# Counting a graph's edges: ten ranges of 128 targets with one-hot rows over all sources, in place of twenty ranges of 64 targets by two source halves

## The chip, the cores and the metric

The kernel runs on one core of one Trainium2 chip. The metric is the device time of one execution in microseconds; the median of the runs is what is compared. Engines are named as in the profile: PE is TensorE's matmul, PEld its weight load, DVE is VectorE, ACT is ScalarE, POOL is GpSimd, and SP is the engine whose queue issues most of the transfers.

## What is computed

The reference is one graph layer on 1250 nodes of 512 features and 41250 edges, sorted by their target:

```
xn = _layernorm(x, axis=-1)
x = x + gnn(xn, edge_index, ...) + mix(xn[None], ...)[0]
x = x + ffn(_layernorm(x, axis=-1)[None], ...)[0]
```

`gnn` is attention over the edges: for every edge a score `q[dst] . k[src]`, a softmax over the edges of one target, and the weighted sum of `v[src]`. `mix` is a linear attention, and `ffn` a mixture of 32 experts with two chosen for each node.

The kernel doesn't walk the edges in `gnn`. It makes the dense table of 1250 targets by 1250 sources that says how many edges lead from a source to a target, and does dense attention with the counts as multipliers. Making that table is the stage that is changed.

## The kernel before, in words

`gps_layer` runs its stages one after the other, each in a block of its own: norm, mix, count, fold, attend, join, experts, combine. A stage starts when all engines have ended the one before.

**Codes (`Edges`, in the norm stage).** The edges lie as 110 blocks (`NEB`) of 375 (`EB`), and a block as three steps (`SUB`) of 125 edges, one on each partition. `make_codes` makes two numbers for each edge. `upper` is 1 where the source is 625 (`SIDE`) or more; the column number is the source less 625 times `upper`, and the code is twice the target plus `upper`. So each target has two codes, one for each half of the sources. `make_spans` finds, for each of 20 ranges of 64 targets (`WIN`, `NW`), the first and the last block that holds one of its targets; it makes the number of blocks even (`SETS` is 2) and at least four. The spans are loaded into registers when a range begins, so that the loops run only over the blocks of that range.

**Counting (`stage_count`).** For one block, DVE makes two things. `dst_hot` (L424) is one operation over 128 codes by three steps: 1 where the edge's code is that of the column. `src_hot` (L426) is one row of 625 for each step: 1 where the edge's column number is that of the column. PE then multiplies, for each step, `dst_hot` of 125 edges by 128 codes with `src_hot` of 125 edges by 625 columns, as two matmuls of 313 and 312 columns (`HALVES`, L456) into two banks of `acc`; sums build up over all the blocks of a range. Both tiles have two buffers (`ring`), and DVE may begin a block when PE has read the one before the last (`hot_used`). PE waits for each `src_hot` row (`hot_ready`).

Each engine walks the ranges in `windows`: two blocks written out, then the load of the next range's span, then a loop over the rest. When a range ends, PE multiplies zeros into both banks to close the sums (L464), ACT copies them out as 16-bit integers (L439), and SP stores them in `counts_dram` (L395).

POOL fills `dst_no`, the code numbers that `dst_hot` is compared with, one iota of 384 numbers for each range (L403), range after range from the start of the stage; DVE waits at each range for its own. Behind the last iota it clears `zero_rows`, and then SP issues a transfer of 6 MB that clears `slots_in` (L390). SP's first work in the stage is to load the fold stage's weights.

Of the kernel before, what the change touches and what calls it, by code (L numbers as in the profile page):

```python
# [15 lines left out]
ALU = mybir.AluOpType  # L16
# [3 lines left out]
P = 128  # L20
# [12 lines left out]
EB = 375  # L33
NEB = EDGES // EB
SUB = EB // TOK
STEPS = NEB * SUB
WIN = 64
SIDES = 2
SIDE = N // SIDES
NW = 20  # L40
SETS = 2
MID = SIDES * N // 2
EPS = 1e-5
# [87 lines left out]
class Edges:  # L131


    def __init__(self, b, src, dst):
# [3 lines left out]
        self.side_no = b.sb("g_side_no", [TOK, SIDE], F16)  # L138
        self.span_row = b.sb("g_span_row", [1, 2 * NW], I32)

    def open(self, tmp):
        self.raw = tmp.sb("g_raw", [NEB, 2, EB], I32)
        self.row = tmp.sb("g_row", [NEB, 2, EB])
        self.upper = tmp.sb("g_upper", [NEB, EB])
        self.code_row = tmp.sb("g_code_row", [NEB, 2, EB])
        self.reach = tmp.sb("g_reach", [NEB, 2])
        self.block_no = tmp.sb("g_block_no", [NW, NEB])
        self.window = tmp.sb("g_window", [NW, 2])
        self.over = tmp.sb("g_over", [NW, 2, NEB])
        self.at = tmp.sb("g_at", [NW, 2, NEB])  # L150
        self.span = tmp.sb("g_span", [NW, 2])
        self.blocks = tmp.sb("g_blocks", [NW, 2])
        self.span_int = tmp.sb("g_span_int", [NW, 2], I32)
        self.turn_bank = [tmp.ps(f"g_turn{w}", [P, 512]) for w in range(2)]
        self.reach_bank = tmp.ps("g_reach_bank", [P, 512])
        self.loaded = tmp.sem("g_loaded")
        self.iota_ready = tmp.sem("g_iota_ready")
        self.step = tmp.sem("g_step")
        self.reach_ready = tmp.sem("g_reach_ready")
        self.code_ready = tmp.sem("g_code_ready")  # L160
        self.turned = tmp.sem("g_turned")
        self.reach_spread = tmp.sem("g_reach_spread")
        self.span_ready = tmp.sem("g_span_ready")
        self.span_loaded = tmp.sem("g_span_loaded")
        self.links = 0
# [10 lines left out]
    def make_iotas(self, pool):  # L176
        pool.iota(self.window[:, :], [[WIN - 1, 2]], base=0, channel_multiplier=WIN,
                  allow_small_or_imprecise_dtypes=True).then_inc(self.iota_ready, 1)
        pool.iota(self.block_no[:, :], [[1, NEB]], base=0, channel_multiplier=0,
                  allow_small_or_imprecise_dtypes=True).then_inc(self.iota_ready, 1)  # L180
        pool.iota(self.side_no[:, :], [[1, SIDE]], base=0, channel_multiplier=0,
                  allow_small_or_imprecise_dtypes=True).then_inc(self.iota_ready, 1)

    def make_codes(self, dve):

        dve.wait_ge(self.loaded, 32)
        self.link(dve, dve.tensor_copy(self.row[:, :, :], self.raw[:, :, :]))
        dve.tensor_reduce(self.reach[:, 0:1], self.row[:, 1, :], AX.X, ALU.min).then_inc(self.reach_ready, 1)
        dve.tensor_reduce(self.reach[:, 1:2], self.row[:, 1, :], AX.X, ALU.max).then_inc(self.reach_ready, 1)
        self.link(dve, dve.tensor_scalar(self.upper[:, :], self.row[:, 0, :], float(SIDE), None, ALU.is_ge))  # L190
        dve.scalar_tensor_tensor(self.code_row[:, 0, :], self.upper[:, :], -float(SIDE), self.row[:, 0, :],
                                 ALU.mult, ALU.add).then_inc(self.code_ready, 1)
        dve.scalar_tensor_tensor(self.code_row[:, 1, :], self.row[:, 1, :], float(SIDES), self.upper[:, :],
                                 ALU.mult, ALU.add).then_inc(self.code_ready, 1)

    def turn(self, pe, ident):
        pe.wait_ge(self.reach_ready, 2)
# [144 lines left out]
def stage_count(nc, edges, counts, fold_inputs, slots_in):  # L342


    HALVES = (slice(0, 313), slice(313, SIDE))
    with ExitStack() as ctx:
        b = Buffers(nc, ctx)
        src_hot = b.sb("c_src_hot", [TOK, SETS, SUB, SIDE], BF16)
# [2 lines left out]
        zeros = b.sb("c_zeros", [TOK, 512], BF16)  # L351
        count_out = [b.sb(f"c_count_out{i}", [P, SIDE], U16) for i in range(2)]
        zero_rows = b.sb("c_zero_rows", [CAP, D])
        acc = [b.ps(f"c_acc{i}", [P, 2, 512]) for i in range(2)]
        consts = b.sem("c_consts")
        dst_no_ready = b.sem("c_dst_no_ready")
        hot_ready = b.sem("c_hot_ready")
# [29 lines left out]
        def _(sp):  # L387
# [3 lines left out]
                         zero_rows[:, :].unsqueeze(1).to_broadcast([CAP, EXPERTS, D])).then_inc(cleared, 16)  # L391
            flat = counts.rearrange("n (s c) -> (n s) c", s=SIDES)
            for w in range(NW):
# [39 lines left out]
        def _(act):  # L433
            for w in range(NW):
                act.wait_ge(counted, w + 1)
                if w >= 2:
                    act.wait_ge(stored[w % 2], 16 * (w // 2))
                for i, cols in enumerate(HALVES):
                    ins = act.activation(count_out[w % 2][:, cols], acc[w % 2][:, i, 0:cols.stop - cols.start], ACT.Copy)  # L439
# [3 lines left out]
        def _(pe):  # L443
# [8 lines left out]
            def add(w, r, ring, opens):  # L452
                for k in range(SUB):
                    pe.wait_ge(hot_ready, serial)
                    for i, cols in enumerate(HALVES):
                        ins = pe.matmul(acc[w % 2][:, i, 0:cols.stop - cols.start], dst_hot[:, ring, :, k],  # L456
# [4 lines left out]
            def end(w):  # L461
                for i, cols in enumerate(HALVES):
                    n = cols.stop - cols.start
                    ins = pe.matmul(acc[w % 2][:, i, 0:n], zeros[:, 0:P], zeros[:, 0:n], start=False, stop=True)  # L464
                ins.then_inc(counted, 1)
# [1782 lines left out]
def gps_layer(nc, x, src, dst, gnn, mix, ffn, out):  # L2248

    counts = nc.dram_tensor("counts_dram", (NW * WIN, N), U16, kind="Internal").ap()  # L2250
    hidden = nc.dram_tensor("hidden_dram", (N, D), F32, kind="Internal").ap()
# [5 lines left out]
    with ExitStack() as ctx:  # L2257
# [3 lines left out]
        with ExitStack() as nodes:  # L2261
            b_nodes = Buffers(nc, nodes)
            xnT = [b_nodes.sb(f"xnT_{k}", [P, DC, NS], F32R) for k in ("hi", "lo")]
            mixed_norm = b_nodes.sb("mixed_norm", [TOK, 2, NT])
            graph = nodes.enter_context(ExitStack())
            edges = Edges(Buffers(nc, graph, "right"), src, dst)
            with ExitStack() as rows:
                xrow = Buffers(nc, rows).sb("xrow", [TOK, NT, D])
                stage_norm(nc, x, edges, ident, xnT[0], xnT[1], xrow)
                stage_mix(nc, xrow, ident, mix["w_qkv"], mix["w_out"], mix["norm_gamma"], mixed, mixed_norm)  # L2270
            fold_bias = b_nodes.sb("fold_bias", [P, HEADS, DC])
            row_shift = b_nodes.sb("row_shift", [TOK, NT, HEADS])
            value_bias = b_nodes.sb("value_bias", [TOK, HEADS, D])
            Buffers.reset(nc)
            folded = FoldedWeights(nc, b_nodes)
            with ExitStack() as weights:
                fold_inputs = FoldInputs(Buffers(nc, weights), gnn, folded)
                stage_count(nc, edges, counts, fold_inputs, slots_in)
                graph.close()
                stage_fold(nc, fold_inputs, folded, ident, xnT, fold_bias, row_shift, value_bias, hidden)  # L2280
            stage_attend(nc, xnT, counts, folded, fold_bias, row_shift, value_bias, ident, hidden, hidden_stats, x,
                         mixed, mixed_norm, mix["out_gamma"], gnn["beta"], base)
# [31 lines left out]
```

## Time and profile before

| | us |
|---|---|
| median of three runs | 1976.64 |
| lowest and highest run | 1974.12, 1980.75 |
| the profiled execution | 1973.11 |
| its span, first to last instruction | 1971.4 |
| counting: first operation of DVE to fold's first matmul | 232.2 to 451.2 |

The profile is of one execution. Times in it are counted from the start of its span. Busy time of PE is modelled from pipelined matmuls; the distance between the starts of matmuls that follow each other tells more than the duration of one. A granted clock of 1.00 is 2.4 GHz, of 0.50 is 1.2 GHz.

### The profile page before, as it was taken

How to read it: one execution, taken by the hardware profiler on the slowest of the kernel's cores; microseconds unless marked ns; L12 is line 12 of the kernel's file. 1: busy time of each engine (PE TensorE's matmuls, PEld its weight loads, DVE VectorE, ACT ScalarE, POOL GpSimd, SP SyncE). 2: the span in 40 equal slices, each digit the busy share in tenths (PEclk: the TensorE clock that was granted, in tenths of full speed). 3: DMA queues.
4: the chain of work that ended last, by engine and by line, in shares of the span. 5: the costliest groups of instructions: out<-in, count | busy, mean ns of one | idle time of the engine just before them, and what ended most of it. 6: DMA issues, size and time to landing. Idle time of an engine off the chain costs nothing. (4 is left out here: it accounts for less than half of the span.)

```text
span 1971.4 us, 25945 instructions
## 1 busy us (share of the span) xinstructions
PE 1650.9 (84%) x9079; PEld 1351.2 (69%) x9079; DVE 1072.6 (54%) x2175; ACT 464.5 (24%) x812; POOL 162.6 (8%) x153
## 2 busy tenths in 40 slices
PE   2889558888999889999999999999999404599993
PEld 2777323336888679897898888988988404488871
DVE  7425689995554246455454554554545443265655
ACT  1422100003332022112122221131212101255540
POOL 0000340000000034410000000000000002200005
PEclk9899869997999999999999999999999756699995
DMA  2100440003542143222011201111111171699975
GB/s 101 43 1 22 132 159 20 17 17 125 181 160 100 57 118 90 87 70 71 28 55 40 83 27 37 56 49 55 46 36 52 49 235 49 200 359 358 342 260 158
DMA packets 106221, 204.24 MB, mean 104 GB/s; under 512 B 11221, under 2 KB 14037, under 8 KB 106171
## 3 DMA queue, kind: packets, MB, share of 16 engines
q1 hardware_dynamic: 76401, 149.50, 22.7%
q10 hardware_dynamic: 18250, 35.62, 5.2%
q0 software_dynamic: 11520, 18.48, 3.5%
q8 instruction: 27, 0.44, 0.1%
q14 instruction: 23, 0.19, 0.0%
HBM read 153.51 MB, written 50.03 MB: 103 GB/s over the span
## 5 line engine op out<-in xcount | busy, mean ns | idle before, releaser
L456 PE MATMUL c_acc<-c_src_hot,c_dst_hot 125*128 125x313 bf16 x852 | 150.7, 314 | 68.1 <-DVE c_src_hot L426 63.5
L456 PEld LDWEIGHTS c_acc<-c_src_hot,c_dst_hot 125*128 125x128 bf16 x852 | 63.9, 107 | 155.2 <-DVE c_src_hot L426 138.3
L426 DVE TENSOR_SCALAR c_src_hot<-g_side_no,g_col 125x625 bf16<-125x625 f16 x426 | 166.1, 449 | 0.1
L1051 ACT ACTIVATE a_score<-a_score,a_shift 125x1254 f32<-125x1254 f32 x40 | 53.8, 1345 | 348.3 <-DVE a_shift L1129 348.3
L2150 PEld LDWEIGHTS e_mid_bank<-e_rows_t,e_weights 128*128 128x128 f32 x1024 | 121.0, 194 | 3.7 <-ACT e_rows_t L2042 0.2
L2150 PE MATMUL e_mid_bank<-e_rows_t,e_weights 128*128 128x98 f32 x1024 | 120.7, 277 | 0.0
L2097 DVE TENSOR_TENSOR e_down_lo<-e_weights,e_down_hi 128x512 fp32r<-128x512 f32 x128 | 79.9, 687 | 66.6 <-ACT e_down_hi L2055 66.6
L1201 PE MATMUL a_bank_c<-xnT_hi,a_query_w_hi 128*128 (+1 forms) x336 | 98.7, 294 | 8.6 <-DVE a_query_w_lo L1095 8.6
L1201 PE MATMUL a_bank_c<-xnT_lo,a_query_w_hi 128*128 (+1 forms) x336 | 96.5, 287 | 0.0
L1201 PE MATMUL a_bank_c<-xnT_hi,a_query_w_lo 128*128 (+1 forms) x336 | 96.2, 286 | 0.0
L2055 ACT ACTIVATE e_down_hi<-e_weights 128x512 fp32r<-128x512 f32 x128 | 70.1, 618 | 55.5 <-PEq L2166 32.1
L1166 DVE SCALAR_TENSOR_TENSOR a_hold<-a_bank_b,a_inv_den,a_hold 125x512 f32<-125x512 f32 x20 | 15.0, 751 | 123.2 <-PE a_bank_b L1238 123.2
L1238 PE MATMUL a_bank_a<-a_value_hi,a_prob_t_hi 125*125 125x512 f32 x200 | 80.4, 402 | 0.0
L1238 PE MATMUL a_bank_b<-a_value_lo,a_prob_t_hi 125*125 125x512 f32 x200 | 79.2, 396 | 0.0
L1238 PE MATMUL a_bank_b<-a_value_hi,a_prob_t_hi 125*125 125x512 f32 x200 | 79.0, 395 | 0.0
L1238 PE MATMUL a_bank_a<-a_value_hi,a_prob_t_lo 125*125 125x512 f32 x200 | 78.9, 395 | 0.0
L1238 PE MATMUL a_bank_a<-a_value_lo,a_prob_t_hi 125*125 125x512 f32 x200 | 78.9, 395 | 0.0
L1238 PE MATMUL a_bank_b<-a_value_hi,a_prob_t_lo 125*125 125x512 f32 x200 | 78.8, 394 | 0.0
L1123 DVE SCALAR_TENSOR_TENSOR a_score<-a_no_edge,row_shift,a_bank_a 125x1254 f32<-125x1254 bf16 x20 | 30.4, 1521 | 80.3 <-PE a_bank_a L1224 80.3
L1201 PEld LDWEIGHTS a_bank_c<-xnT_hi,a_query_w_hi 128*128 128x128 f32 x336 | 67.0, 199 | 9.0 <-DVE a_query_w_lo L1095 9.0
L1134 DVE SCALAR_TENSOR_TENSOR a_score<-a_count,a_score 125x1254 f32<-125x1254 uint16 x40 | 61.0, 1524 | 19.9 <-ACT a_score L1051 19.8
L1965 PE MATMUL j_bank<-ident,xn 125*128 125x125 f32 x40 | 7.2, 361 | 74.2 <-DVE xn L1888 74.2
(401 smaller groups left out, 3895.9 us busy)
## 6 DMA issues: line engine op xcount, KB each, us to landing
e_weights<-in_L_ffn_W SPq DMA_DIRECT2D x64, 1024.0 KB, 14.5
a_count<-counts_dram SPq DMA_DIRECT2D x40, 305.2 KB
a_hold<-hidden_dram ACTq DMA_DIRECT2D x20, 500.0 KB
hidden_dram<-a_hold ACTq DMA_DIRECT2D x20, 500.0 KB
slots_in_dram<-c_zero_rows SPq DMA_DIRECT2D x1, 6272.0 KB
e_rows<-slots_in_dram SPq DMA_DIRECT2D x32, 196.0 KB
slots_out_dram<-e_out ACTq DMA_DIRECT2D x32, 196.0 KB
query_fold<-query_fold_dram SPq DMA_DIRECT2D x5, 1024.0 KB
```

The costliest lines, as they stand in the source:

```text
L426: dve.tensor_scalar(src_hot[:, ring, k, :], edges.side_no[:, :], edges.col[:, bass.ds(r * SUB + k, 1)], None, ALU.is_equal).then_inc(hot_r ...
L456: ins = pe.matmul(acc[w % 2][:, i, 0:cols.stop - cols.start], dst_hot[:, ring, :, k], src_hot[:, ring, k, cols], start=opens and k == 0, s ...
L1051: act.activation(score[t][:, :], score[t][:, :], ACT.Exp, bias=shift[:, t:t + 1], scale=SCALE).then_inc(exp_done, 1)
L1123: dve.scalar_tensor_tensor(score[t][:, :].rearrange("p (b n) -> p b n", b=NB), no_edge[:, :].rearrange("p (b n) -> p b n", b=NB), row_shif ...
L1134: dve.scalar_tensor_tensor(score[t][:, :], count[t][:, :], 1.0, score[t][:, :], ALU.mult, ALU.mult, accum_out=den[:, t:t + 1]).then_inc(we ...
L1166: dve.scalar_tensor_tensor(hold[:, t, :], bank[0:TOK, 0, :], inv_den[:, t:t + 1], hold[:, t, :], ALU.mult, ALU.add).then_inc(added, 1)
L1201: ins = pe.matmul(half(bank_c, m), query_w[x][:, c, P * m:P * (m + 1)], xnT[y][:, c, bass.ds(g * GRP, GRP)], start=(c == 0 and n == 0), st ...
L1238: ins = pe.matmul(banks[t][0:TOK, 0, :], prob_t[x][:, s, TOK * t:TOK * (t + 1)], value[y][:, s, :], start=(s == 0 and n == 0), stop=(s == ...
L1965: ins = pe.transpose(bank[u % 4][:, TOK * i:TOK * (i + 1)], xn2[:, t, P * c:P * (c + 1)], ident[0:TOK, 0:TOK])
L2055: act.activation(down_t[k % 2][0][:, c, :], down[k][:, c, :], ACT.Copy).then_inc(down_hi, 1)
L2097: ins = dve.tensor_tensor(down_t[k % 2][1][:, c, :], down[k][:, c, :], down_t[k % 2][0][:, c, :].bitcast(F32), ALU.subtract)
L2150: ins = pe.matmul(mid_bank[k % 2][:, CAP * h:CAP * (h + 1)], up[k][:, c, P * h:P * (h + 1)], rows_t[k % 2][:, c, :], start=(c == 0), stop= ...
```

## The change

The counting goes by ten ranges of 128 targets, and a row covers all 1250 sources. There is one code for each target, so the 128 rows of a range's table are 128 targets, where before they were 64 targets twice. `upper` and the arithmetic with it are gone: both numbers of an edge are copied as they are. A `src_hot` row has 1250 columns, and PE multiplies it in three matmuls of 418, 418 and 414 columns into three banks, with three closing matmuls and three copies on ACT. The iotas are ten, and a store moves 128 rows of 1250 counts.

```diff
-WIN = 64
-SIDES = 2
+WIN = 128
+SIDES = 1
 SIDE = N // SIDES
-NW = 20
+NW = 10
...
-        self.link(dve, dve.tensor_scalar(self.upper[:, :], self.row[:, 0, :], float(SIDE), None, ALU.is_ge))
-        dve.scalar_tensor_tensor(self.code_row[:, 0, :], self.upper[:, :], -float(SIDE), self.row[:, 0, :],
-                                 ALU.mult, ALU.add).then_inc(self.code_ready, 1)
-        dve.scalar_tensor_tensor(self.code_row[:, 1, :], self.row[:, 1, :], float(SIDES), self.upper[:, :],
-                                 ALU.mult, ALU.add).then_inc(self.code_ready, 1)
+        dve.tensor_copy(self.code_row[:, :, :], self.row[:, :, :]).then_inc(self.code_ready, 2)
...
-    HALVES = (slice(0, 313), slice(313, SIDE))
+    HALVES = (slice(0, 418), slice(418, 836), slice(836, SIDE))
...
-        acc = [b.ps(f"c_acc{i}", [P, 2, 512]) for i in range(2)]
+        acc = [b.ps(f"c_acc{i}", [P, len(HALVES), 512]) for i in range(2)]
```

## Rows read from the trace of the kernel before

**Rows 1.** The page's 40 slices: busy tenths, and the granted clock in tenths.

```profile
DVE  7425689995554246455454554554545443265655
PEclk9899869997999999999999999999999756699995
```

**Rows 2.** Groups by line, 229 to 449 us: busy us, mean ns, idle before.

```profile
L426 DVE TENSOR_SCALAR c_src_hot<-g_side_no,g_col 125x625 bf16<-125x625 f16 x426 | 166.1, 449 | 0.1
L456 PEld LDWEIGHTS c_acc<-c_src_hot,c_dst_hot 125*128 125x128 bf16 x852 | 63.9, 107 | 155.2 <-DVE c_src_hot L426 138.3 <-issue 5.5
L424 DVE TENSOR_TENSOR c_dst_hot<-c_dst_no,g_code 125x384 bf16<-125x384 f16 x142 | 59.8, 421 | 15.8 <-PE c_acc L456 8.9 <-POOL c_dst_no L403 4.8 <-issue 1.9
```

**Rows 3.** DVE in order of time: start, length to the last one's end, what.

```profile
238.29 0.41 DVE L424 TENSOR_TENSOR c_dst_hot<-c_dst_no,g_code 125x384 bf16<-125x384 f16 x1
238.62 5.42 DVE L426 TENSOR_SCALAR c_src_hot<-g_side_no,g_col 125x625 bf16<-125x625 f16 x3
243.97 0.41 DVE L424 TENSOR_TENSOR c_dst_hot<-c_dst_no,g_code 125x384 bf16<-125x384 f16 x1
...
300.05 0.43 DVE L424 TENSOR_TENSOR c_dst_hot<-c_dst_no,g_code 125x384 bf16<-125x384 f16 x1
300.39 0.97 DVE L426 TENSOR_SCALAR c_src_hot<-g_side_no,g_col 125x625 bf16<-125x625 f16 x3
301.26 0.43 DVE L424 TENSOR_TENSOR c_dst_hot<-c_dst_no,g_code 125x384 bf16<-125x384 f16 x1
...
433.33 0.42 DVE L424 TENSOR_TENSOR c_dst_hot<-c_dst_no,g_code 125x384 bf16<-125x384 f16 x1
...
434.93 0.42 DVE L424 TENSOR_TENSOR c_dst_hot<-c_dst_no,g_code 125x384 bf16<-125x384 f16 x1 [0.29 <-PE c_acc L456]
```

**Rows 4.** PE in order of time, at the starts of two ranges.

```profile
302.14 0.97 PE L456 MATMUL c_acc<-c_src_hot,c_dst_hot 125*128 125x313 bf16 x6
...
432.56 0.43 PE L464 MATMUL c_acc<-c_zeros 125*128 125x313 bf16 x2
...
436.23 2.96 PE L456 MATMUL c_acc<-c_src_hot,c_dst_hot 125*128 125x313 bf16 x18 [1.09 <-DVE c_src_hot L426]
```

**Rows 5.** POOL in order of time.

```profile
232.46 35.98 POOL L403 IOTA c_dst_no<- 125x384 f16 x19
```

**Rows 6.** Stretches: from:to, length, PE busy (instructions), granted clock, DMA share, GB/s.

```profile
268.00:272.00 4.00, 2.86 (x13) 0.50 0.48 162
...
286.00:290.00 4.00, 3.74 (x16) 0.57 0.89 291
290.00:447.00 157.00, 126.86 (x773) 1.00 0.07 22
```

**Rows 7.** All engines in order of time, from counting to fold.

```profile
447.52 0.43 PE L464 MATMUL c_acc<-c_zeros 125*128 125x313 bf16 x2
447.98 0.76 ACT L439 ACTIVATE c_count_out<-c_acc 128x313 uint16<-128x313 f32 x2 [4.09 <-PE c_acc L464]
...
451.21 0.28 PE L793 MATMUL f_bias_bank<-ident,f_bias_in 32*128 32x32 f32 x1 [3.27 <-PEq L346]
```

**Rows 8.** Single lines: duration ns lowest/median/highest, first and last start.

```profile
L456 PE MATMUL c_acc<-c_src_hot,c_dst_hot x852: 293/298/468, 234.7 to 447.4; 125*128 125x313 bf16 x86, 125*128 125x312 bf16 x85
L426 DVE TENSOR_SCALAR c_src_hot<-g_side_no,g_col x426: 367/381/2119, 232.5 to 446.8; 125x625 bf16<-125x625 f16 x142
```

**Rows 9.** DVE lines of other stages: groups (busy, mean ns) and durations (lowest/median/highest).

```profile
L1143 DVE TENSOR_TENSOR a_prob_t_lo<-a_bank_b,a_prob_t_hi 125x1000 fp32r<-125x1000 f32 x20 | 24.0, 1200 | 5.2 <-ACT a_prob_t_hi L1057 5.2
L1143 DVE TENSOR_TENSOR a_prob_t_lo<-a_bank_a,a_prob_t_hi 125x250 fp32r<-125x250 f32 x20 | 8.2, 408 | 0.0
L1118 DVE TENSOR_SCALAR a_no_edge<-a_count x40: 472/479/1516, 733.1 to 1525.3; 125x1254 bf16<-125x1254 uint16 x40
L1123 DVE SCALAR_TENSOR_TENSOR a_score<-a_no_edge,row_shift,a_bank_b x20: 1521/1522/1522, 746.8 to 1528.7; 125x1254 f32<-125x1254 bf16 x20
L1134 DVE SCALAR_TENSOR_TENSOR a_score<-a_count,a_score x40: 1466/1466/2410, 744.0 to 1533.3; 125x1254 f32<-125x1254 uint16 x40
```

**Rows 10.** DVE in order of time, in the norm stage.

```profile
9.40 0.55 DVE L191 SCALAR_TENSOR_TENSOR g_code_row<-g_upper,g_row 110x375 f32<-110x375 f32 x1
...
12.57 1.29 DVE L302 BATCH_NORM_STATS2 n_stats<-xrow 125x6 f32<-125x512 f32 x2 [0.97 <-DMA xrow<-in_x]
```

More of the change, by code:

```diff
@@ L143, in open @@
         self.row = tmp.sb("g_row", [NEB, 2, EB])
-        self.upper = tmp.sb("g_upper", [NEB, EB])
         self.code_row = tmp.sb("g_code_row", [NEB, 2, EB])
```

## The prediction

> **What bounds the kernel now.** I went from the whole to the one stage that the change touches. The slices of the page [rows 1] put the counting stage in the fifth to tenth of 40 slices, and show VectorE (DVE) at 9 there while TensorE's granted clock dips. The groups of 229 to 449 us [rows 2] name the work: 426 one-hot rows over 625 sources (L426), 142 one-hot target blocks (L424), 852 matmuls (L456); a block is one L424 and three L426. The next view is order in time. In the steady part a block starts every 1.21 us (300.05 to 301.26), and its last row ends as the next block begins, so DVE never rests [rows 3]; TensorE (PE) does six matmuls in 0.97 us when their data lies ready [rows 4], and else waits for DVE. DVE is the bound, PE at 80% of the pace is close behind.
>
> Two stretches are slower. From 232 to 268 us a block takes 5.67 us (238.29 to 243.97): each L426 lasts until one of GpSimd's 20 target-number iotas is over, 19 of which run back to back in 35.98 us [rows 3, 5]. And once per range, where the engines load the next range's block numbers, DVE's pitch is 1.60 instead of 1.21 (433.33 to 434.93), while PE restarts 0.6 us after its data is ready (436.23; the block that starts at 434.93 has its first row at about 435.65) [rows 3, 4].
>
> From 290 to 447 us PE's granted clock is 1.00 (2.4 GHz); from 268 to 272 it is 0.50 (1.2 GHz), and it is 0.57 in 286 to 290, behind a PE gap of 2.7 us at a range's start, with the DMA queues 0.89 busy [rows 6]. The fold stage's first matmul stands at 451.21, 3.7 us behind the last count matmuls [rows 7]: the stage is serial with what follows, so each microsecond here is one in the total.
>
> **What changes, and what each part costs.**
>
> *Number of blocks.* The sorted target list fixes it: 41250 edges are 110 blocks of 375. Each range boundary falls inside a block that is then counted twice: 110 + 19 = 129 blocks before, and 13 of the 20 ranges have an odd number and are rounded up, so 142 [rows 2]. With ten ranges: 110 + 9 = 119; three are odd, so 122 blocks, 366 rows. 14% fewer blocks, but each row is twice as wide.
>
> *A row of 1250.* Not in the trace. A 625 row takes 381 ns (median) and the next starts 0.29 us later: three in 0.97 us, so (0.97 - 0.38)/2 [rows 3, 8]. Unpacked VectorE work costs (1200 - 408)/750 = 1.06 ns an element [rows 9]; 625 elements in a pitch of 290 ns is under half of that, so the row is already packed four to a tick, 0.264 ns an element, 165 ns for the extra 625. Duration about 546 ns, pitch 0.455 us. The nearest row of that width is L1118, 1254 elements of 16 bits in 479 ns [rows 9]; it has no per-partition operand. The wide L1123, which has one, takes 1522 ns against 1466 of L1134, which has none [rows 9]: 56 ns, and 479 + 56 = 535 confirms the size. Bounds for the pitch: 0.39 (479 less the 0.09 by which rows overlap) and 0.46. I take 0.455: same line, same operands. L424 keeps its 384 elements, 0.34 us from its start to the first row [rows 3]. A DVE block is then 0.34 + 3 x 0.455 = 1.70 us.
>
> The Trainium skill (VectorE: DVE Perf Modes, on the TRN2 errata) states 58 cycles of 0.96 GHz plus the elements over the packing factor for a VectorE operation, and advises larger tiles because the fixed part is paid per instruction. By it a row of 625 would take, as an estimate, 0.22 us, less than the 0.29 that the trace shows between starts, so the fixed part is larger here; a row of 1250 would take 0.39, and the block 1.50 us.
>
> *PE.* Three matmuls of 418 columns per row in place of two of 313. Six of 313 take 0.97 us, one alone 0.298, so (0.97 - 0.30)/5 = 0.134 between starts [rows 4, 8]; 418 columns give 0.178, a row 0.535, a block 1.60 us at 2.4 GHz. PE rises from 0.80 us of 1.21 to 1.60 of 1.70. Per range come three closing matmuls, 0.53 us (now two in 0.43 us [rows 4]), and the late restart. In a range of 12 blocks DVE needs 12 x 1.70 + 0.39 = 20.8 us, PE 19.2 + 0.53 + 0.6 to 1.3 = 20.3 to 21.0. The two-block ring lets PE lag about 0.9 us before DVE waits. I charge 0.3 us per range for that (between 0 and 1.2).
>
> *GpSimd.* Ten iotas instead of 20. Nine follow the first, so nine rows (three blocks) run at one per iota in place of nineteen. Free pace begins at 232.2 + 6.1 + 2 x 5.67 = 249.6 us, where the seventh block now starts at 266.6 and is free at 269.6. That is the gain of the change. A wider row could stretch each iota by its 0.165 us, 1.5 us in all; I take 0.
>
> *Off the path.* In the norm stage L190 to L193 (three small operations) become one copy; the statistics after them wait 0.97 us for x's DMA [rows 10], which hides this, and costs at most 1 us either way if it didn't. Evictions (L439) stay hidden but for the last. The zero fill of slots_in waits for the last iota and starts near 250 instead of 269 us; it only meets the loads that are already landing. The counts land in the same layout.
>
> *Sum, from the first block.* 249.6; then 118 pitches of 1.70 = 200.6; nine ranges' register loads at 0.39 = 3.5; PE's share 9 x 0.3 = 2.7; the start at 1.2 GHz, where a PE block costs 3 x 3 x 0.348 = 3.1 us, until the clock rises (now it reads 0.50 up to 272, and full blocks had come since 269.6 [rows 3, 6]): 3 (0 to 8); one long range start under the zero fill: 2 (0 to 4). The last block starts at 461.4 us, against 445.9 now. Behind it: the rows end 0.5 later, PE's last row and three closings 0.5 later, three evictions of 418 and a double store instead of two of 313 about 1.3 later [rows 7]: 2.3. Fold starts 17.8 us later. The profiled execution took 1973.1 us, so 1990.9; it lies 3.5 us below the median of 1976.64, and the forecast for a median is 1994.
>
> **The rivals.**
>
> 1. *PE-bound, not slower.* If the pitch of a wide row is 0.39 us, the fixed part being better hidden in long rows, DVE's block is 1.51 and PE decides at 1.60. Then 119 blocks x 1.60 = 190.4 plus 9 x 0.53 for closings is 195.2, and with 3 for the cold clock and 2.3 at the end the stage ends 4 to 5 us later: about 1981, within 0.3%. If the cold start is hidden too, 1977. It decides as soon as the pitch is under 0.42. For it: L1118's 479 ns. Against: L1118 lacks the operand. The skill's rule above gives the same 1981; the trace disagrees with it at 625. A chance of 0.12. To be clearly faster PE would have to run without a gap: 357 rows x 0.521 = 186 us behind 249.6, ended at 436 plus closings, still only 4 us sooner than now. 0.02.
>
> 2. *The clock.* PE now has a gap at each range's start, and more work behind it. If the clock fell to 1.2 GHz at each, as in 286 to 290, 4 us at 0.57 lose 1.7 us of PE's time, nine times 15 us, which DVE no longer hides: about 2010, more if it stays down longer. Against: through 290 to 447 us the clock held 1.00 with one such gap of about 1.1 us in each range [rows 4, 6]. 0.09.
>
> 3. *The wide row is not packed by four.* At two to a tick a row costs 0.33 us more; 357 x 0.33 is 118 us: about 2112. L1118 speaks against it [rows 9]. 0.02.
>
> **How the numbers follow.** Forecast 0.75: slower by 0.9%, 1986 to 2009 by the ends given above (PE's share 0 to 11, cold start 0 to 8, fill 0 to 4). Rival 1 0.14, clock 0.09, unpacked 0.02. The range 1980 to 2010 leaves out about 2 in 10. A measurement of this kernel tells some 0.3% from no change, 6 us: slower means above 1982.6. Chances: faster 0.02, same 0.12, slower 0.86.
>
> **What would show it.** 366 L426 rows at a median near 545 ns, 1098 matmuls, ten iotas; free pace from about 250 us; a steady block pitch of 1.70 us on DVE with PE's waits for DVE nearly gone; nine long pitches near 2.1; the first fold matmul near 469 us, and everything behind it moved by the same amount. A pitch near 1.60 with DVE waiting for PE would be rival 1; a granted clock under 1.00 beyond 290 us rival 2; a row near 0.88 us rival 3. A first fold matmul at or before 451 us would make the prediction wrong.

## The result, and the profile after

The changed kernel takes 1993.12 us (median of six runs, 1987.85 to 2001.77) against 1975.38 us (six runs of the kernel before): a ratio of 1.0095, with a 95% interval of 1.007 to 1.012. It is slower by some 18 us. Its profiled execution spans 1991.0 us, 19.6 more than that of before; the stretch from counting's first operation on DVE to fold's first matmul grew from 219.0 to 236.8 us, which is 17.8 of them. Another 1.05 us lie ahead of it and 0.8 behind.

The changed lines sit five lines higher: L426 is now L421, L456 is L451, L403 is L398. The page's slices first, busy tenths and granted clock; they look much as before [rows 1], and the average hides the change.

```profile
DVE  6425699997544144645545454454545433265645
PEclk9899899997999999999999999999999756699995
```

The groups of 229 to 470 us (busy us, mean ns, idle before), and two lines alone (lowest/median/highest ns), which answer [rows 2, 8]:

```profile
L421 DVE TENSOR_SCALAR c_src_hot<-g_side_no,g_col 125x1250 bf16<-125x1250 f16 x366 | 194.3, 589 | 0.0
L451 PEld LDWEIGHTS c_acc<-c_src_hot,c_dst_hot 125*128 125x128 bf16 x1098 | 109.1, 104 | 126.8 <-DVE c_src_hot L421 55.8 <-issue 3.6
L419 DVE TENSOR_TENSOR c_dst_hot<-c_dst_no,g_code 125x384 bf16<-125x384 f16 x122 | 51.1, 419 | 10.0 <-PE c_acc L451 5.1 <-POOL c_dst_no L398 4.8
...
L421 DVE TENSOR_SCALAR c_src_hot<-g_side_no,g_col x366: 528/542/17322, 233.6 to 463.8; 125x1250 bf16<-125x1250 f16 x183
L451 PE MATMUL c_acc<-c_src_hot,c_dst_hot x1098: 336/340/555, 251.0 to 464.9; 125*128 125x418 bf16 x183
```

366 rows in 122 blocks, 1098 matmuls, a row at a median of 542 ns. The new thing is the highest row: 17322 ns, where it was 2119. DVE in order of time shows where (start, length, what), beside [rows 3]:

```profile
233.25 0.43 DVE L419 TENSOR_TENSOR c_dst_hot<-c_dst_no,g_code 125x384 bf16<-125x384 f16 x1 [4.76 <-POOL c_dst_no L398]
233.59 18.57 DVE L421 TENSOR_SCALAR c_src_hot<-g_side_no,g_col 125x1250 bf16<-125x1250 f16 x3
252.08 0.41 DVE L419 TENSOR_TENSOR c_dst_hot<-c_dst_no,g_code 125x384 bf16<-125x384 f16 x1
...
254.43 0.43 DVE L419 TENSOR_TENSOR c_dst_hot<-c_dst_no,g_code 125x384 bf16<-125x384 f16 x1 [0.57 <-PE c_acc L451]
...
257.37 0.42 DVE L419 TENSOR_TENSOR c_dst_hot<-c_dst_no,g_code 125x384 bf16<-125x384 f16 x1 [1.15 <-PE c_acc L451]
...
320.07 0.42 DVE L419 TENSOR_TENSOR c_dst_hot<-c_dst_no,g_code 125x384 bf16<-125x384 f16 x1
...
322.25 0.43 DVE L419 TENSOR_TENSOR c_dst_hot<-c_dst_no,g_code 125x384 bf16<-125x384 f16 x1 [0.38 <-PE c_acc L451]
322.59 1.45 DVE L421 TENSOR_SCALAR c_src_hot<-g_side_no,g_col 125x1250 bf16<-125x1250 f16 x3
323.96 0.41 DVE L419 TENSOR_TENSOR c_dst_hot<-c_dst_no,g_code 125x384 bf16<-125x384 f16 x1
```

The first row stands from 233.59 to 250.9, through all nine iotas that follow the first one on POOL; before, a row got through behind each iota:

```profile
233.52 17.05 POOL L398 IOTA c_dst_no<- 125x384 f16 x9
```

Then the steady part: a block every 1.70 us (322.25 to 323.96), and 2.18 once in a range (320.07 to 322.25). PE in order of time [rows 4], and stretches with PE busy and granted clock [rows 6] (here the other engines stand between: busy and count of PE, PEld, DVE, ACT, POOL, then clock, DMA share, GB/s):

```profile
257.69 16.56 PE L451 MATMUL c_acc<-c_src_hot,c_dst_hot 125*128 125x418 bf16 x90 [0.48 <-issue]
...
316.35 3.37 PE L451 MATMUL c_acc<-c_src_hot,c_dst_hot 125*128 125x418 bf16 x18
320.32 16.55 PE L451 MATMUL c_acc<-c_src_hot,c_dst_hot 125*128 125x418 bf16 x90 [0.59 <-DVE c_src_hot L421]
```

```profile
256.00:258.00 2.00, 1.51 (x7) 0.53 (x5) 0.85 (x3) 0.00 (x0) 0.00 (x0) 0.78 0.88 273
258.00:262.00 4.00, 4.00 (x25) 2.28 (x23) 3.54 (x9) 0.00 (x0) 0.00 (x0) 1.00 0.90 299
...
290.00:460.00 170.00, 165.72 (x907) 89.38 (x906) 167.28 (x393) 10.71 (x24) 0.00 (x0) 1.00 0.04 15
```

PE hardly rests: ninety matmuls in 16.56 us, with a gap of 0.6 us once in a range. The clock reads 1.00 from 258 to 460 us. The end of the stage [rows 7]:

```profile
465.11 0.69 PE L459 MATMUL c_acc<-c_zeros 125*128 125x418 bf16 x3
465.84 1.34 ACT L434 ACTIVATE c_count_out<-c_acc 128x418 uint16<-128x418 f32 x3 [15.68 <-PE c_acc L459]
...
470.08 0.28 PE L788 MATMUL f_bias_bank<-ident,f_bias_in 32*128 32x32 f32 x1 [4.28 <-PEq L341]
```

And the norm stage [rows 10], where the codes' arithmetic is gone and the wait for x has grown from 0.97 to 1.95 us: DVE comes to it 0.5 us sooner, and x's transfer lands 0.5 us later in this execution:

```profile
13.06 1.29 DVE L297 BATCH_NORM_STATS2 n_stats<-xrow 125x6 f32<-125x512 f32 x2 [1.95 <-DMA xrow<-in_x]
```

### The profile page after: what moved, and what is told of

The parts are those of the page before. It is cut to its first block and busy times, and to the rows that moved or that the text cites. A ratio compares the mean times of both kernels' runs of the same rounds, so it can differ in the third digit from the quotient of the medians.

```text
span 1991.0 us, 25975 instructions
## 1 busy us (share of the span) xinstructions
PE 1705.3 (86%) x9315; PEld 1397.2 (70%) x9315; DVE 1091.9 (55%) x2093; ACT 462.1 (23%) x802; POOL 142.5 (7%) x143
## 5 line engine op out<-in xcount | busy, mean ns | idle before, releaser
L451 PE MATMUL c_acc<-c_src_hot,c_dst_hot 125*128 125x418 bf16 x1098 | 205.7, 344 | 31.7 <-DVE c_src_hot L421 31.2
L451 PEld LDWEIGHTS c_acc<-c_src_hot,c_dst_hot 125*128 125x128 bf16 x1098 | 109.1, 104 | 126.8 <-DVE c_src_hot L421 55.8
L421 DVE TENSOR_SCALAR c_src_hot<-g_side_no,g_col 125x1250 bf16<-125x1250 f16 x366 | 194.3, 589 | 0.0
```

Source lines behind the costliest of these rows:

```text
L421: dve.tensor_scalar(src_hot[:, ring, k, :], edges.side_no[:, :], edges.col[:, bass.ds(r * SUB + k, 1)], None, ALU.is_equal).then_inc(hot_r ...
```

## The experiments

The moment at which counting starts varies between executions from 230 to 237 us whatever the kernel, and what follows fold's first operation takes 1513 to 1527 us, so kernels are compared by the stage: from its first L424 (L419) to fold's first operation. It is 219.0 us before and 236.8 after. The theory was the prediction's: DVE sets the pace at 1.70 us a block, and the iotas decide the start. The rivals: PE shares in the pace; PE's low clock decides the start. The question that the trace had added was why the first row waits.

**The iotas taken off POOL, in both kernels.** ACT, idle there, makes the other ranges' numbers from the first.

```diff
-            for w in range(1, NW):
-                numbers(w)
...
+            act.wait_ge(dst_no_ready, 1)
+            for w in range(1, NW):
+                act.activation(dst_no[:, w, :, :], dst_no[:, 0, :, :], ACT.Copy, bias=float(P * w)).then_inc(dst_no_ready, 1)
```

> The changed kernel, with one iota on POOL for the first range; the target numbers of the other nine ranges are made from it on ACT (a copy plus 128 times the range). The result is the same. Theory: the first wide row waits 17.3 us for the nine iotas that follow the first, and this wait is on the path. Then the first row takes about 0.55 us, the second block starts about 1.8 us behind the first in place of 18.8, and the time falls by 14 to 17 us, to 1976 to 1979; the steady pitch stays 1.70 us. Rival: the slow start is PE's, at a granted clock of 0.50 with 3.1 us a block, and the iotas only fill that time; then the time falls by less than 5 us.

The changed kernel so edited takes 1978.67 us against 1978.39 of before beside it, ratio 0.9998 (0.997 to 1.003): with this edit the change costs nothing that can be measured against the kernel before, where without it the ratio is 1.0095. The stage is 223.4 us, 13.4 less, a little under what I had expected for the time. DVE in order of time:

```profile
230.46 0.43 DVE L417 TENSOR_TENSOR c_dst_hot<-c_dst_no,g_code 125x384 bf16<-125x384 f16 x1 [4.74 <-POOL c_dst_no L398]
...
232.41 0.41 DVE L417 TENSOR_TENSOR c_dst_hot<-c_dst_no,g_code 125x384 bf16<-125x384 f16 x1
...
235.79 0.43 DVE L417 TENSOR_TENSOR c_dst_hot<-c_dst_no,g_code 125x384 bf16<-125x384 f16 x1 [1.61 <-PE c_acc L452]
...
238.69 0.43 DVE L417 TENSOR_TENSOR c_dst_hot<-c_dst_no,g_code 125x384 bf16<-125x384 f16 x1 [1.10 <-PE c_acc L452]
```

The second block follows after 1.95 us instead of 18.8, which wins 16.9 us. The next two are 3.38 and 2.90 us long and wait for PE, which is still at the low clock (mean 0.58 in 228 to 240). The rival's mechanism is there, but these two blocks were slow before the edit too (2.34 and 2.94), so it takes back only 1.0 us. Another 2.5 us are lost later. The first range start now falls into the time of the zero fill: PE has a gap of 2.04 us, the granted clock falls behind it (1.00 in 258 to 262, 0.51 in 262 to 264), and three of four blocks take 3.14, 2.55 and 2.90 us (the first is shown):

```profile
255.70 0.42 DVE L417 TENSOR_TENSOR c_dst_hot<-c_dst_no,g_code 125x384 bf16<-125x384 f16 x1
...
258.84 0.42 DVE L417 TENSOR_TENSOR c_dst_hot<-c_dst_no,g_code 125x384 bf16<-125x384 f16 x1 [1.34 <-PE c_acc L452]
...
260.79 18.14 PE L452 MATMUL c_acc<-c_src_hot,c_dst_hot 125*128 125x418 bf16 x90 [2.04 <-DVE c_src_hot L419]
...
262.00:264.00 2.00, 2.00 (x8) 0.91 (x6) 1.23 (x4) 0.00 (x0) 0.00 (x0) 0.51 0.97 351
```

> The kernel before with the same edit: one iota on POOL, the numbers of the other nineteen ranges on ACT. Theory: seven blocks lose 4.46 us each at one row per iota (the last of them 1.7), 28 us in all, of which PE's start at the low clock takes back some 3; the time falls to about 1950, below both kernels, and the steady pitch stays 1.21 us. Rival: the low clock decides the start, and the time falls by less than 10 us.

1953.74 us (four runs) against 1978.39, ratio 0.987 (0.984 to 0.991); the stage is 190.8 us, 28.2 less, at the same pitch of 1.21 us:

```profile
232.39 0.42 DVE L422 TENSOR_TENSOR c_dst_hot<-c_dst_no,g_code 125x384 bf16<-125x384 f16 x1 [4.79 <-POOL c_dst_no L403]
...
300.56 0.41 DVE L422 TENSOR_TENSOR c_dst_hot<-c_dst_no,g_code 125x384 bf16<-125x384 f16 x1
...
301.77 0.41 DVE L422 TENSOR_TENSOR c_dst_hot<-c_dst_no,g_code 125x384 bf16<-125x384 f16 x1
...
423.16 0.28 PE L794 MATMUL f_bias_bank<-ident,f_bias_in 32*128 32x32 f32 x1 [3.27 <-PEq L346]
```

This version is faster than both kernels: the iotas cost the kernel before more than the change does. With the edit in both kernels, the change itself costs 32.7 us of the stage (223.4 against 190.8). Without the edit 14.8 of these don't show, since the queue of iotas costs the changed kernel 13.4 us and the kernel before 28.2.

**The columns of a row.** A one-sided row of another width, of which PE reads the first 1250 or 625.

```diff
-        self.side_no = b.sb("g_side_no", [TOK, SIDE], F16)
+        self.side_no = b.sb("g_side_no", [TOK, 1251], F16)
...
-        pool.iota(self.side_no[:, :], [[1, SIDE]], base=0, channel_multiplier=0,
+        pool.iota(self.side_no[:, :], [[1, 1251]], base=0, channel_multiplier=0,
...
-        src_hot = b.sb("c_src_hot", [TOK, SETS, SUB, SIDE], BF16)
+        src_hot = b.sb("c_src_hot", [TOK, SETS, SUB, 1251], BF16)
```

> The changed kernel with rows of 1251 columns, of which PE reads 1250. It asks why a row of 625 got through after each iota and a row of 1250 only after all nine. If it is the odd number of columns, rows of 1251 pass one per iota: first rows of 2 us, the fourth block at about 17.4 us behind the first (now 24.1), and the time about 3 to 6 us shorter. If it is the width (a longer row finds the next iota started), the first row lasts about 17.3 us as now and the time is as now, within 3 us.

> The kernel before with rows of 626 columns, of which PE reads 625. If an even number of columns is what makes a row wait for all iotas, the first row lasts about 36 us, the six blocks that now run beside the iotas all come behind them, and the time is some 8 us longer. If it is the width, the rows pass one per iota, 1.9 us each, and the time is as before, within 3 us.

The row lines of the two (1251 in the changed kernel, 626 in the kernel before):

```profile
L421 DVE TENSOR_SCALAR c_src_hot<-g_side_no,g_col x366: 530/542/17322, 237.0 to 467.0; 125x1251 bf16<-125x1251 f16 x183
```

```profile
L426 DVE TENSOR_SCALAR c_src_hot<-g_side_no,g_col x426: 366/378/36059, 236.4 to 458.7; 125x626 bf16<-125x626 f16 x142
```

Rows of 1251 wait as 1250 do, so an odd number doesn't help; and one column more in the kernel before makes its first row wait 36.06 us, for all nineteen iotas, with the stage 8.3 us longer (227.3). So it is not the width either. Neither reading stands.

> The changed kernel with rows of 1253 columns, of which PE reads 1250. Rows of 625 passed one per iota; 626, 1250 and 1251 waited for all of them, so it is neither the width nor an odd number. 1253 shares with 625 that four into it leaves one over, so that one half of the row is a pair longer than the other. If that is what lets a row pass, the first rows last about 2 us each and the fourth block stands at about 17.4 us behind the first (now 24.1). If it is not (the place of the tiles, say), the first row lasts 17.3 us again.

Rows of 1253 pass. The row and the iota line:

```profile
L421 DVE TENSOR_SCALAR c_src_hot<-g_side_no,g_col x366: 527/540/2211, 230.8 to 456.2; 125x1253 bf16<-125x1253 f16 x183
```

```profile
L398 POOL IOTA c_dst_no<- x10: 1930/1934/2587, 227.8 to 246.0; 125x384 f16 x10
```

The fourth block stands 17.66 us behind the first, as expected if rows pass, and the stage is 232.0 us, 4.8 shorter than with 1250. That fits the expectation's number, but doesn't show its reason, that the row's own columns let it pass: the iota of the norm stage had become 1253 long as well.

> The kernel before with rows of 629 columns, of which PE reads 625. Rows of 625 and 1253 passed one per iota, and 626, 1250 and 1251 waited for all; but two halves of 625 in the changed kernel waited for all as well. 629 leaves one over when divided by four, as 625 and 1253 do. If the number of columns decides, the rows pass one per iota and the fourth block stands 17.4 us behind the first. If it does not, and what decides lies elsewhere (the moment at which a row meets the iotas), the first row may last 36 us.

629 columns pass too, one row per iota (highest 2118 ns; fourth block at 17.44 us; stage 218.75).

> The changed kernel once more. If the wait of the first row is a property of the kernel, the row lasts 17.3 us again and the second block stands 18.8 us behind the first. If it is settled by chance in each execution, rows may pass one per iota this time.

> The kernel before once more. If passing is a property of the kernel, the rows beside the iotas last 1.9 us each again and the seventh block stands 34.4 us behind the first. If it is settled by chance in each execution, the first row may last 36 us this time, with the end of the stage some 8 us later.

Both repeat: in the changed kernel the first row lasts 17.32 us again and the second block stands at 18.83; in the kernel before, the seventh block at 34.44. The stages are 236.55 and 218.75 us. It is a property of the kernel, not chance.

**The iota of the norm stage.** One line in the rows had been left aside: in all kernels whose rows pass, POOL's first target iota takes 2.587 or 2.588 us, in all whose rows wait 2.573 or 2.574, and that iota runs before any row. The last iota ahead of it on POOL is that of the column numbers in the norm stage, which has as many numbers as a row had columns. So its length was changed, and the tile that it fills with it; every tile starts at the same address in both programs, so the place of the tiles can't be what decides:

```diff
-        self.side_no = b.sb("g_side_no", [TOK, SIDE], F16)
+        self.side_no = b.sb("g_side_no", [TOK, 1253], F16)
...
-        pool.iota(self.side_no[:, :], [[1, SIDE]], base=0, channel_multiplier=0,
+        pool.iota(self.side_no[:, :], [[1, 1253]], base=0, channel_multiplier=0,
...
-                    dve.tensor_scalar(src_hot[:, ring, k, :], edges.side_no[:, :], edges.col[:, bass.ds(r * SUB + k, 1)], None,
+                    dve.tensor_scalar(src_hot[:, ring, k, :], edges.side_no[:, 0:SIDE], edges.col[:, bass.ds(r * SUB + k, 1)], None,
```

> The changed kernel with one iota of the norm stage, that of the column numbers (L180), over 1253 numbers in place of 1250; the rows on DVE read the first 1250 and are as wide as in the changed kernel. In the kernels whose rows pass (625, 629, 1253) POOL's first target iota already takes 2.587 us, before any row; in those whose rows wait (626, 1250, 1251, and the two halves of 625 from 1250 numbers) it takes 2.573. If the length of that earlier iota decides, and not the row, the first target iota takes 2.587 us here, the rows of 1250 pass one per iota, the fourth block stands at about 17.6 us behind the first (now 24.1), and fold starts 4 to 6 us sooner. If the row decides, the first row lasts 17.3 us and the stage 236.8 us as now.

```profile
L421 DVE TENSOR_SCALAR c_src_hot<-g_side_no,g_col x366: 527/539/2212, 236.9 to 462.3; 125x1250 bf16<-125x1250 f16 x183
```

```profile
L398 POOL IOTA c_dst_no<- x10: 1929/1931/2587, 233.9 to 252.0; 125x384 f16 x10
```

```profile
242.86 0.40 DVE L419 TENSOR_TENSOR c_dst_hot<-c_dst_no,g_code 125x384 bf16<-125x384 f16 x1
...
248.55 0.40 DVE L419 TENSOR_TENSOR c_dst_hot<-c_dst_no,g_code 125x384 bf16<-125x384 f16 x1
...
254.24 0.40 DVE L419 TENSOR_TENSOR c_dst_hot<-c_dst_no,g_code 125x384 bf16<-125x384 f16 x1
```

With rows of 1250 as in the changed kernel, the rows pass one per iota, the blocks stand 5.69 us apart, and the stage is 232.0 us. The length of an iota that ran 230 us earlier decides. In the whole time the 4.8 us don't show: 1993.50 us, ratio 1.0084 (1.005 to 1.012), against 1.0095 for the changed kernel.

**Who sets the pace.** First a third of PE's work left out, then a third of DVE's.

```diff
-                    for i, cols in enumerate(HALVES):
+                    for i, cols in enumerate(HALVES[:2] if not (opens and k == 0) else HALVES):
                         ins = pe.matmul(acc[w % 2][:, i, 0:cols.stop - cols.start], dst_hot[:, ring, :, k],
```

> The changed kernel with PE's third matmul of each row left out (the last 414 sources are not counted); DVE's work is whole. Theory: DVE sets the pitch, so blocks still start every 1.70 us and fold starts only 1 to 5 us sooner, from the start at the low clock (a PE block of 2.1 us there in place of 3.1) and the nine range starts. Rival: PE sets it or shares in it; then the pitch falls clearly below 1.70 and fold starts more than 8 us sooner.

The stage is 232.8 us, 4.0 less. Blocks still start every 1.70 us (DVE in order of time), and now PE's weight loads wait for DVE 287 times (260 to 455 us: us in total, times, longest):

```profile
410.56 0.44 DVE L419 TENSOR_TENSOR c_dst_hot<-c_dst_no,g_code 125x384 bf16<-125x384 f16 x1
...
412.25 0.44 DVE L419 TENSOR_TENSOR c_dst_hot<-c_dst_no,g_code 125x384 bf16<-125x384 f16 x1
...
PEld c_acc L451 <- DVE c_src_hot L421: 130.8, 287, 1.7
```

```diff
-                for k in range(SUB):
+                for k in range(SUB - 1):
                     dve.tensor_scalar(src_hot[:, ring, k, :], edges.side_no[:, :], edges.col[:, bass.ds(r * SUB + k, 1)], None,
-                                      ALU.is_equal).then_inc(hot_ready, 1)
+                                      ALU.is_equal).then_inc(hot_ready, 1 + k)
...
-                                        src_hot[:, ring, k, cols], start=opens and k == 0, stop=False)
+                                        src_hot[:, ring, min(k, SUB - 2), cols], start=opens and k == 0, stop=False)
```

> The changed kernel with the third row of each block left out on DVE (PE reads the second row again in its place, so a third of the edges is counted at wrong sources); PE's work is whole. It shows what PE alone allows. Theory: DVE's block falls to 0.34 + 2 x 0.455 = 1.25 us and PE becomes the bound at 1.60 us a block; a range of 12 takes 19.2 and 0.5 to 1.5 us more, and fold starts 6 to 12 us sooner. If PE is slower than 0.178 us a matmul of 418 when it is fed without a gap, less than 4 us.

The stage is 225.9 us, 11.0 less. Now DVE waits for PE in 116 blocks, and PE runs without a gap, 126 matmuls (14 blocks) from 395.06 to 417.48, which is 1.60 us a block:

```profile
395.06 22.58 PE L451 MATMUL c_acc<-c_src_hot,c_dst_hot 125*128 125x418 bf16 x126
417.48 0.69 PE L459 MATMUL c_acc<-c_zeros 125*128 125x418 bf16 x3
418.01 19.38 PE L451 MATMUL c_acc<-c_src_hot,c_dst_hot 125*128 125x418 bf16 x108
...
DVE c_dst_hot L419 <- PE c_acc L451: 35.2, 116, 0.9
```

PE also goes through the range's start without the late restart when its work lies ready. DVE is the bound by 0.10 us a block; a quicker row would gain this stage about 11 us at most, since with a third of the rows gone PE holds it there.

**The row's fixed price.** The wide row made by two operations of 625.

```diff
-                    dve.tensor_scalar(src_hot[:, ring, k, :], edges.side_no[:, :], edges.col[:, bass.ds(r * SUB + k, 1)], None,
-                                      ALU.is_equal).then_inc(hot_ready, 1)
+                    for half in (slice(0, 625), slice(625, 1250)):
+                        ins = dve.tensor_scalar(src_hot[:, ring, k, half], edges.side_no[:, half],
+                                                edges.col[:, bass.ds(r * SUB + k, 1)], None, ALU.is_equal)
+                    ins.then_inc(hot_ready, 1)
```

> The changed kernel with each row of 1250 made by two operations of 625; the rest as it is, and the result the same. It prices the fixed part of a VectorE operation, which the wide row pays once. Theory: 0.455 us for 1250 against 2 x 0.29 for two of 625, so a block takes 0.34 + 6 x 0.29 = 2.08 us and the time grows by 118 x 0.38 = 45 us, less up to 4 at the start if rows of 625 pass one per iota as before. Rival (the pitch goes by elements alone, with little fixed part): less than 15 us.

The stage is 279.0 us, 42.2 more; a block every 2.09 us:

```profile
409.84 0.42 DVE L419 TENSOR_TENSOR c_dst_hot<-c_dst_no,g_code 125x384 bf16<-125x384 f16 x1
410.18 1.84 DVE L422 TENSOR_SCALAR c_src_hot<-g_side_no,g_col 125x625 bf16<-125x625 f16 x6
411.94 0.42 DVE L419 TENSOR_TENSOR c_dst_hot<-c_dst_no,g_code 125x384 bf16<-125x384 f16 x1
```

The first of these rows waited for all nine iotas (17.16 us), though it has 625 columns: here the column numbers' iota was 1250 long, which fits with what the change of that iota showed.

## Why the prediction was right, and the step in it that failed

The forecast was 1994 us, by 0.9% slower, and 1993.12 was measured. The mechanism and its main terms held; one step failed, and reserves that were too large hid it.

- *Blocks and rows.* 122 blocks, 366 rows, 1098 matmuls, ten iotas, as counted.
- *The wide row.* 545 ns and a pitch of 0.455 us were forecast, from the row of 625 and a price an element out of another stage; 542 ns and 0.455 were measured, (1.45 - 0.54)/2 from 322.59 on. The check by L1123 against L1134 was weaker than I took it for: L1123 also reads `a_bank_b`, a bank that PE writes, and L1134 doesn't [rows 9], so their 56 ns aren't the operand's alone, and no run prices the operand. The block is 1.70 us as summed. Two halves cost 42 us more, so the fixed part of an operation is what the wide row saves. The Trainium skill (VectorE: DVE Perf Modes, on the TRN2 errata) is borne out in that a larger tile pays the fixed part once. By its 58 cycles a row of 1250 would take an estimated 0.39 us; the measured 0.455 between two starts, and 0.542 for a row, decide against that size here.
- *Who binds.* DVE, with PE 0.10 us behind: without a third of PE's work the pitch stays 1.70, without a third of DVE's it is 1.60, the two numbers of the sum. Rival 1 would have needed a pitch under 0.42 us. Rival 2 asked for a clock that falls at range starts; it read 1.00 at all of them. With the iotas on ACT it did fall at one, behind a PE gap of 2.04 us under the zero fill; the gaps in the changed kernel were 0.6 us.
- *The failed step: GpSimd.* I let nine rows pass beside the nine iotas, with the fourth block at 17.4 us behind the first. It stands at 24.1: one row passed none of them and waited 17.3 us for all nine. Of the difference of 6.7 only 1.9 us is something else, the wait for PE at its low clock, in which the first range's load falls too. The trace of before showed rows that pass [rows 3, 5], and I took it for a property of rows and iotas. The kernel with an iota of 1253 in the norm stage is the one in which the step would have held: its fourth block stands at 17.64, and its stage is 4.8 us shorter. So where this step holds, the stage grows by 13.0 us, and not by the sum's 17.8.
- *The reserves.* Behind the fourth block I had 211.8 us to the last one: 200.6 of pitches, 6.2 for nine range starts, 3 for the low clock and 2 for the zero fill. Measured are 205.2: 200.6, then 3.9 for eight range starts that cost 0.45 to 0.62 us each (the load of 0.39 and about 0.1 for PE, not 0.3; the last range loads nothing, and the first one's lies ahead of the fourth block), 0.6 for the clock, and nothing for the zero fill: PE ran ninety matmuls in 16.56 us right through it, since no range began in that time. (With the iotas on ACT one did, and its three slow blocks cost 3.0 us more than a range start elsewhere.) Too much by 6.6 us, as the start was too little by 6.7.
- *The end.* 2.3 us later was forecast, 2.2 measured (7.53 from the last block's start to fold, 5.34 before).
- *Off the path.* The codes' arithmetic in the norm stage was hidden by x's transfer, as said.

So the sum came out at the 17.8 us that were measured by two errors of nearly the same size and opposite sign. The reserves stayed within their bounds; the start had no bound for such a wait, only 1.5 us for a wider row. That the single number came so close is luck; the direction and the size of the main term aren't.

## What to carry to other kernels

An engine that is the bound pays for elements and for instructions: count both. Here 14% fewer blocks didn't pay for twice the columns: a wide row costs less than two narrow ones (a pitch of 0.455 us against twice 0.29), but more than one, and each step of 125 edges needed only one before, so a block went from 1.21 to 1.70 us. And look at the start of a stage: setup work on POOL that runs beside VectorE cost this stage 13.4 us in the changed kernel and 28.2 us in the kernel before, there more than the 17.8 us that the change cost, and ACT, which was idle, could do it (ratio 0.987).

## What the runs showed of the hardware

In every run a VectorE row that met a queue of iotas on GpSimd outlasted them: it ended behind one iota (a row of about 2 us) or behind the whole queue (17.3 us for nine, 36.1 for nineteen). It ended 0.18 us behind the iota's end where it had 625 columns and 0.34 us where it had 1250 (only the row that also met the memset behind the queue ended later), about what its elements take by themselves: 0.165 and 0.33 us at the forecast's 0.264 ns an element, which the two pitches bear out. The Trainium skill (SBUF — State Buffer, Who interferes with whom) says that GpSimd and VectorE, in its modes that use two ports, share a port pair as a lock that is held for a whole instruction, and that the other engine is blocked for so long. The trace agrees in that a row waits for an iota's end. It doesn't show an iota that waits for a row: the nine of the changed kernel take 17.05 us where no row passes between them, and 17.12 to 17.14 where wide rows do. Whether VectorE gets its turn between two iotas that follow each other, these runs show both ways, and by something remote:

| numbers in the norm stage's iota | columns of a row | first target iota, us | longest row, us |
|---|---|---|---|
| 625 | 625 | 2.587 | 2.12 |
| 629 | 629 | 2.588 | 2.12 |
| 1253 | 1253 | 2.587 | 2.21 |
| 1253 | 1250 | 2.587 | 2.21 |
| 626 | 626 | 2.573 | 36.06 |
| 1250 | 1250 | 2.573 | 17.32 |
| 1251 | 1251 | 2.573 | 17.32 |
| 1250 | 625 twice | 2.573 | 17.16 |

The three lengths after which rows pass leave one over when divided by four; the others leave two or three. Where rows pass, POOL's later target iotas also last 0.01 to 0.03 us longer (1.93 to 1.95 against 1.92), and the first one, which no row meets, lasts 0.014 us longer. That an earlier iota's length decides is shown by the two kernels with rows of 1250 and iotas of 1250 and 1253: the rows waited in both profiled executions of the first and passed in the one of the second. What in POOL keeps it over 230 us, and whether the remainder by four is the rule (no length that leaves none was tried), stays open.
